# Attention in an eight-core transformer kernel: queries turned in the ring of score banks, a new order of steps, and the last two head pairs' value products taken pair by pair

## The chip, the cores and the metric

One Trainium2 chip, one program on 8 cores. Each pair of cores works on one of the 4 batches (both cores of a pair do the same work) and no data is exchanged. The metric is the device time in microseconds (us) of the slowest core.

## The reference

```python
x = x + 0.5 * L0_ffn(layernorm(x))      # masked attention over 16 heads of 8, then experts
x = x + L0_attn(layernorm(x))           # unmasked attention, 16 heads of 8
x = x + 0.5 * L0_ffn(layernorm(x))
x = x + 0.5 * L1_ffn(layernorm(x))      # sparse attention over chosen tokens
x = x + L1_attn(layernorm(x))           # four additive-attention layers
x = x + 0.5 * L1_ffn(layernorm(x))

attn = softmax(einsum('bhnd,bhmd->bhnm', q * hd ** -0.5, k))      # L0_attn; masked: where(tril) first
out  = einsum('bhnm,bhmd->bhnd', attn, v) @ w_proj + b_proj       # x: (4, 512, 128) float32
```

## The kernel before, in words

The stages run one after the other: setup, masked attention (names `mla_...`), experts, unmasked attention (`att_...`), masked attention again (the trace gives it the same names), experts, and four further stages that the change doesn't touch. All three attentions are one function, `attention`, with `causal` true or false. It holds 512 tokens as 4 tiles of 128, and goes over the 16 heads as 8 pairs `p` (two heads `j`) and 4 quads `g` (two pairs).

The steps of a pair `p`, with TensorE's lines:

- `turn_max`: the pair's queries and keys are transposed (L889, 8 transposes) into bank 0; ScalarE copies them out in three `turn_max_out` steps (L710, L721).
- `max` (8 a pair, for token tile t and head j): a score product (L917, 512 columns bf16) into one of three banks S1; VectorE takes the row's maximum (L813; in the masked stages L810). After its eighth, GpSimd writes the maxima into the query parts in four small steps (`max_rows`, L626 to L632).
- `turn_q`: the queries, now with their maxima, are transposed again (L889, 4 transposes); VectorE copies them out (`turn_q_out`, L819). In the masked stages they take an entry in a ring of three banks S2; in the unmasked stage they lie in bank 0, beside what `turn_max` writes.
- `score` (8 a pair unmasked: for key tile kt and head j; 6 masked): the product with keys as rows (L941) into the next bank of the ring S2; ScalarE writes its exponential (L732), in the masked stages GpSimd then clears what the mask hides (`select`, L643).
- `av` (4 a quad, one for each key tile): values and a column of ones times the probabilities, for the quad's four heads at once, float32, each head in its own 32 rows of the bank AV (L958). Quads 0 and 1 share one accumulation, quads 2 and 3 the other: quad 1 and 3 read the values through a window shifted by 16 columns. The last quad's products of the upper 256 tokens go to bank 7 instead. The first two quads are copied out (L737), turned (`o`, L1002) and normalised by VectorE (`o_out`, L825, L828) in the middle of the stage; `av` of quad 2 waits for that.
- `end`: after `half_ps[0]`, ScalarE copies the lower and the upper half (L741, L742), VectorE adds bank 7 to the upper (L839), TensorE turns each half (`half_turned`, L982, two transposes each), VectorE normalises (L825, L828), then L988, ScalarE L745, the projection L995, and VectorE adds to the residual (L847). In the masked stages that residual is made by GpSimd after its last `select` (L662, then four L665).

The order on each engine comes from a planner: every step gets a due time in units of one eighth of a pair (constants at L477 to L510), the steps are sorted by it, and each engine issues its own in that order. A step is called below by its name and numbers, as max(7,3,1) or score(1,0). `keep_clock` (L133) issues products that nobody reads. `wait_x_free` makes a step that writes bank 0 wait for the reader of the step before; `wait_s2_free` makes an entry of the ring wait for the reader of the entry three before.

Before, the unmasked order on TensorE has, between score(1,0) and the second av step: score(1,0) max(2,3,0) score(1,1) turn_max(4) max(2,3,1) score(1,2) max(3,0,0) score(1,3) max(3,0,1) score(1,4) max(3,1,0) **av(0,0)** score(1,5) max(3,1,1) turn_q(2) score(1,6) max(3,2,0) score(1,7) max(3,2,1) **av(0,1)**. At the end: max(7,3,1) score(6,2) av(2,2) score(6,3..5) av(2,3) turn_q(7) score(6,6..7) score(7,0..4) av(3,0) score(7,5..6) av(3,1) score(7,7) av(3,2) av(3,3). In the masked stages: av(2,2) score(7,1..4) av(3,0) score(7,5) av(3,1) av(3,3) av(3,2).

Of the kernel before, what the change touches and what calls it, by code (L numbers as in the profile page):

```python
# [17 lines left out]
P = 128  # L18
# [7 lines left out]
H = 16  # L26
# [114 lines left out]
def open_buffers(nc, ctx, k):  # L141
# [11 lines left out]
    k.centre = sb("centre", [P, P])  # L153
    k.w_qkv_in = sb("w_qkv_in", [P, 3 * D])
# [55 lines left out]
def open_attention(nc, ctx, k):  # L210
# [6 lines left out]
    k.v_ones = sb("v_ones", [P, NT, H, 48])  # L217
# [3 lines left out]
def setup(nc, k, a):  # L221

    w = k.raw
    with ExitStack() as ctx:
        take = Semaphores(nc, ctx, k)
        consts = take("consts_made")
        with Part(k) as block:
# [17 lines left out]
            def _(pool):  # L245
# [7 lines left out]
                pool.memset(k.v_ones[:, :, :, 16 + HD:17 + HD], 1.0).then_inc(k.ones_made, 1)  # L253
# [16 lines left out]

def make_masks(pool, k):
# [7 lines left out]
    pool.memset(k.q_parts[:, :, :, 51:SLOT], 0.0).then_inc(k.masks_ok, 1)  # L279

# [69 lines left out]
def attention(nc, k, name, causal, fold=None, a=None):  # L350
# [10 lines left out]
    with ExitStack() as ctx:  # L361
# [46 lines left out]
        XQ = TQ  # L408
# [15 lines left out]
        PAIRS = H // 2  # L424

# [74 lines left out]
        for g in range(QUADS):  # L500
# [3 lines left out]
            final = g == QUADS - 1  # L504
            if final:
                timed += [(e + last_av, ("av", g, kt)) for e, kt in zip(ends, key_order)]
            else:
# [21 lines left out]
        def wait_x_free(eng, x_was):  # L529
# [11 lines left out]
            elif kind == "turn_q":  # L541
                eng.wait_ge(q_sb.sem, at[0] + 1)
# [48 lines left out]
        def turned_queries(p):  # L591
            return s2_bank("turn_q", p)[:, 0:256].bitcast(BF16) if causal else XQ

        with Part(k) as block:
# [80 lines left out]
            def _(act):  # L675
# [20 lines left out]
                def values():  # L696
# [3 lines left out]
                    for t in range(NT):  # L700
                        act.mul(v_ones[:, t, :, 16:16 + HD], V[:, P * t:P * t + P].rearrange("p (h e) -> p h e", e=HD),
# [152 lines left out]
            def _(pe):  # L854
# [66 lines left out]
                def turn_q_step(b, p, x_was=None):  # L921
# [5 lines left out]
                    if causal:  # L927
                        wait_s2_free(pe, "turn_q", p)
# [1764 lines left out]
```

## Time and profile before

| what | us |
|---|---|
| median of 2 runs | 429.75 (429.72 to 429.78) |
| the profiled execution's own time | 429.88 |
| its span, slowest of 8 cores (core 5) | 428.2 |
| all cores | 427.2 to 428.2, granted clock 0.999 to 1.0 |
| first masked attention, in core 5's span | about 5 to 63 |
| unmasked attention | about 97 to 165 |
| second masked attention | about 165 to 219 |

The span runs from the first to the last instruction of a core; the profiled execution's time is 1.7 us more. All windows and starts are us from the start of core 5's span. PE is TensorE, PEld its weight loads, DVE VectorE, ACT ScalarE, POOL GpSimd.

### The profile page before, as it was taken

How to read it: one execution, taken by the hardware profiler on the slowest of the kernel's cores; microseconds unless marked ns; L12 is line 12 of the kernel's file. 1: busy time of each engine (PE TensorE's matmuls, PEld its weight loads, DVE VectorE, ACT ScalarE, POOL GpSimd, SP SyncE). 2: the span in 40 equal slices, each digit the busy share in tenths (PEclk: the TensorE clock that was granted, in tenths of full speed). 3: DMA queues.
4: the chain of work that ended last, by engine and by line, in shares of the span. 5: the costliest groups of instructions: out<-in, count | busy, mean ns of one | idle time of the engine just before them, and what ended most of it. 6: DMA issues, size and time to landing. Idle time of an engine off the chain costs nothing.

```text
span 428.2 us, 8994 instructions; the slowest of 8 cores (427.2 to 428.2 us)
## 1 busy us (share of the span) xinstructions
PE 398.6 (93%) x3022; PEld 247.6 (58%) x3022; DVE 284.0 (66%) x1073; ACT 225.1 (53%) x504; POOL 176.5 (41%) x434
## 2 busy tenths in 40 slices
PE   8789999998899999899999999998999999998896
PEld 3544455775333336354466768576788888673365
DVE  6888634348988916888343378774848484838973
ACT  2799744346798774798724344322463636250121
POOL 6786672705611122876650016102735353537000
PEclk9999999999999999999999999999999999999999
DMA  1537000000000000000006650000000000000000
GB/s 44 142 89 225 0 3 1 0 2 1 2 1 2 2 0 2 0 3 2 2 3 199 126 147 23 2 2 2 0 2 2 0 2 0 2 1 2 0 3 25
DMA packets 14174, 11.40 MB, mean 27 GB/s; under 512 B 1512, under 2 KB 13104, under 8 KB 14128
## 3 DMA queue, kind: packets, MB, share of 16 engines
q1 hardware_dynamic: 13440, 10.50, 9.1%
q8 instruction: 24, 0.39, 0.4%
q10 hardware_dynamic: 688, 0.33, 0.3%
q14 instruction: 22, 0.18, 0.2%
HBM read 10.56 MB, written 0.26 MB: 25 GB/s over the span
## 4 chain that ended last, share of the span: by engine, by line
PE 64%; DVE 16%; ACT 8%; POOL 7%; issue 3%; PEldq 1%; DVEq 0%; POOLq 0%; ACTq 0%; PEld 0%
PE bank L958 8%; PE bank L1335 6%; PE bank L133 6%; PE bank L941 6%; PE bank L1320 5%; PE bank L917 4%; DVE att_rowmax L813 3%; PE bank L2592 3%; PE bank L2628 3%; PE bank L2552 2%; PE bank L1811 2%; PE bank L889 2%; ACT mla_probs L732 2%; PE bank L1746 1%; DVE mosa_work L1593 1%
## 5 line engine op out<-in xcount | busy, mean ns | idle before, releaser
L133 PE MATMUL bank<-blank 128*128 128x512 bf16 x226 | 61.2, 382 | 4.1 <-DVE mosa_work L1593 3.3
L810 DVE CUSTOM_DVE_ANT_0 masked<-bank,mask_wide 128x512 bf16<-128x512 f32 (+3 forms) x128 | 56.0, 486 | 8.5 <-PE bank L917 7.7
L732 ACT ACTIVATE mla_probs<-bank 128x512 f32<-128x512 f32 (+1 forms) x96 | 46.1, 532 | 10.5 <-PE bank L941 9.7
L813 DVE TENSOR_REDUCE att_rowmax<-bank 128x1 f32<-128x512 f32 x64 | 40.0, 682 | 3.7 <-PE bank L917 3.7
L732 ACT ACTIVATE att_probs<-bank 128x512 f32<-128x512 f32 x64 | 34.0, 605 | 8.0 <-PE bank L941 7.8
L917 PE MATMUL bank<-attn_kT,mla_qT_max 128*128 128x512 bf16 (+3 forms) x128 | 35.1, 301 | 3.2 <-DVE mla_rowmax L810 2.3
L643 POOL TENSOR_SCALAR_AFFINE_SELECT mla_probs<-mla_probs 128x128 f32<-128x128 f32 (+1 forms) x96 | 30.6, 330 | 15.6 <-ACT mla_probs L732 14.8
L1335 PEld LDWEIGHTS bank<-expert_w,moe_hidden 128*128 128x128 f32 x256 | 30.6, 192 | 7.8 <-issue 5.7
L133 PEld LDWEIGHTS bank<-blank 128*128 128x128 bf16 x226 | 20.5, 101 | 23.0 <-DVE mosa_work L1593 7.3
L1210 ACT ACTIVATE moe_hidden<-bank 128x512 f32<-128x512 f32 x32 | 17.2, 598 | 30.0 <-PE bank L1320 29.9
L1267 DVE SCALAR_TENSOR_TENSOR y<-bank,moe_gates,y 128x128 f32<-128x128 f32 x48 | 13.5, 344 | 29.0 <-PE bank L1335 29.0
L941 PE MATMUL bank<-mla_qT,attn_kT 128*128 128x512 bf16 (+3 forms) x128 | 31.0, 302 | 1.8 <-ACT mla_probs L732 1.8
L1335 PE MATMUL bank<-expert_w,moe_hidden 128*128 128x128 f32 x256 | 31.0, 276 | 0.4 <-ACT moe_hidden L1210 0.4
L1320 PE MATMUL bank<-moe_hT,expert_w 128*128 128x512 f32 x64 | 29.9, 595 | 0.0
L721 ACT COPY attn_kT<-bank 64x512 bf16<-64x512 bf16 x42 | 24.5, 584 | 0.4
L917 PE MATMUL bank<-attn_kT,att_qT_max 128*128 128x512 bf16 x64 | 23.6, 380 | 1.1 <-DVE att_rowmax L813 0.7
L941 PE MATMUL bank<-att_qT,attn_kT 128*128 128x512 bf16 x64 | 23.8, 382 | 0.7 <-DVE att_qT L819 0.2
L958 PE MATMUL bank<-mla_probs,attn_v_ones 128*32 128x256 f32 (+3 forms) x288 | 23.1, 413 | 0.3
L889 PE MATMUL bank<-identb,attn_q_parts 128*128 128x128 bf16 x192 | 18.7, 220 | 3.6 <-DVE attn_q_parts L571 1.3
L941 PEld LDWEIGHTS bank<-mla_qT,attn_kT 128*128 128x128 bf16 x128 | 11.8, 97 | 17.7 <-ACT mla_probs L732 8.7
L917 PEld LDWEIGHTS bank<-attn_kT,mla_qT_max 128*128 128x128 bf16 x128 | 12.1, 97 | 16.4 <-DVE mla_rowmax L810 6.7
L889 PEld LDWEIGHTS bank<-identb,attn_q_parts 128*128 128x128 bf16 x192 | 12.8, 97 | 15.1 <-issue 4.0
(435 smaller groups left out, 867.1 us busy)
## 6 DMA issues: line engine op xcount, KB each, us to landing
mosa_w_qkv<-in_L_ffn_Wqkv SPq DMA_DIRECT2D x1, 1536.0 KB
expert_w<-in_L_ffn_w SPq DMA_DIRECT2D x1, 1024.0 KB, 7.9
add_wp<-in_L_attn_Wp SPq DMA_DIRECT2D x4, 256.0 KB, 6.2
add_w<-in_L_attn_W SPq DMA_DIRECT2D x4, 256.0 KB, 9.5
add_w<-in_L_attn_W SPq DMA_DIRECT2D x1, 1024.0 KB, 13.4
mosa_w_out<-in_L_ffn_Wo SPq DMA_DIRECT2D x1, 512.0 KB
add_wqk<-in_L_attn_Wq SPq DMA_DIRECT2D x1, 512.0 KB, 5.6
add_wqk<-in_L_attn_Wk SPq DMA_DIRECT2D x1, 512.0 KB, 6.3
```

What stands on the lines that cost most here:

```text
L133: pe.matmul(bank[:, :], k.blank[:, 0:P], k.blank[:, :], start=True, stop=True)
L643: pool.affine_select(out=own, in_=own, compare_op=ALU.is_ge, fill=0.0, base=0, pattern=[[0, len(kts)], [1, P]], channel_multiplier=-1).the ...
L721: ins = act.copy(kT[own, p % KEY_BUFS, i - 1, :], TK[own, :])
L732: act.activation(probs[:, g % 2, 2 * (p % 2) + j, at[kt]:at[kt] + w], s2_bank("score", p, r)[:, 0:w], ACT.Exp).then_inc(probs_sb.sem, 1)
L810: dve.tensor_tensor_reduce(k.masked[:, n % 4, 0:keys(t)], S1[n % 3][:, 0:keys(t)], k.mask_wide[:, N - keys(t):N], 1.0, NEG, ALU.add, ALU.m ...
L813: dve.tensor_reduce(row, S1[n % 3][:, 0:keys(t)], AX.X, ALU.max).then_inc(max_read.sem, 1)
L889: ins = pe.transpose(dst[:, P * t:P * t + P], parts[:, t, 2 * p:2 * p + 2, :].rearrange("p h s -> p (h s)"), k.identb[:, :])
L917: ins = pe.matmul(S1[n % 3][:, 0:keys(t)], qT_max[:, p % QUERY_BUFS, P * t:P * t + P], kT[:, p % KEY_BUFS, j, 0:keys(t)], start=True, stop ...
L941: ins = pe.matmul(out[:, col:col + w], kT[:, p % KEY_BUFS, j, P * kt:P * kt + P], qT[:, buf, p % 2, q_from(kt):N], start=True, stop=True)
L958: ins = pe.matmul(to[32 * j:32 * j + 32, lo:hi], v_ones[:, kt, 4 * g + j, 16 * (1 - g % 2):16 * (1 - g % 2) + 32], probs[:, g % 2, j, at[k ...
L1320: ins = pe.matmul(hid_bank(e, c)[:, :], w1[:, e, P * c:P * c + P], hT[:, :], start=True, stop=True)
L1335: ins = pe.matmul(dst, hidden[:, e % 2, c, P * t:P * t + P], w2[:, e, c, :], start=c == 0, stop=c == CH - 1)
```

## The change

Four things. (1) In the unmasked stage the turned queries no longer lie in bank 0: they take an entry in the ring S2, as in the masked stages, so `turn_max` and `turn_q` don't wait for each other's readers, and the ring has 72 entries rather than 64. (2) The unmasked stage gets other due times. (3) In all three attentions quad 3's four `av` steps give way to four `pair_av` steps, two for pair 6 and two for pair 7, each for one pair and two key tiles: the four 32-row groups then hold two heads times two key tiles. Pair 6's go to AV over all 512 tokens, pair 7's lower half to AV, its upper to bank 7. The values are read through windows shifted by 10 and 20 columns, so `v_ones` grows from 48 to 52 columns a head. (4) `half_turned` becomes a product with `pair_sums`, a matrix that turns and also adds the two key tiles' shares; GpSimd makes it once, in the first masked stage.

The new unmasked order on TensorE: score(1,0) max(2,3,0) score(1,1) max(2,3,1) turn_max(4) score(1,2) max(3,0,0) score(1,3) max(3,0,1) score(1,4) max(3,1,0) score(1,5) max(3,1,1) turn_q(2) score(1,6) max(3,2,0) score(1,7) **av(0,0)** max(3,2,1). The `o` step comes 3 score and 2 max steps later, and av(2,0) after score(5,7). At the end: max(7,3,1) score(6,2) av(2,1) score(6,3..5) av(2,2) turn_q(7) score(6,6..7) score(7,0..1) av(2,3) pair_av(6,0) score(7,2..6) pair_av(6,1) score(7,7) pair_av(7,0) pair_av(7,1). In the masked stages nothing moves before: av(2,2) score(7,1) pair_av(6,0) score(7,2..4) pair_av(6,1) score(7,5) pair_av(7,0) pair_av(7,1).

```diff
@@ open_buffers, open_attention, setup
+    k.pair_sums = sb("pair_sums", [P, P])
-    k.v_ones = sb("v_ones", [P, NT, H, 48])
+    k.v_ones = sb("v_ones", [P, NT, H, 52])
-                pool.memset(k.v_ones[:, :, :, 16 + HD:17 + HD], 1.0).then_inc(k.ones_made, 1)
+                pool.memset(k.v_ones[:, :, :, 20 + HD:21 + HD], 1.0).then_inc(k.ones_made, 1)
+def make_pair_sums(pool, k):
+    sums, rows = (m[:, :].rearrange("p (j c) -> p j c", c=32) for m in (k.pair_sums, k.ident))
+    pool.memset(k.pair_sums[:, :], 0.0).then_inc(k.pairs_blank, 1)
+    pool.wait_ge(k.pairs_blank, 1)
+    pool.tensor_copy(sums[:, :, 0:HD + 1], rows[:, :, 0:HD + 1]).then_inc(k.pairs_ok, 1)
+    for i in range(2):
+        own = slice(10 * i + 10, 10 * i + 11 + HD)
+        pool.tensor_tensor(sums[:, 2 * i:2 * i + 2, 16:17 + HD], rows[:, 0:2, own], rows[:, 2:4, own],
+                           ALU.add).then_inc(k.pairs_ok, 1)
@@ make_masks
     pool.memset(k.q_parts[:, :, :, 51:SLOT], 0.0).then_inc(k.masks_ok, 1)
+    make_pair_sums(pool, k)
@@ attention: the due times
+        KEY_PAIRS = (key_order[0:2], key_order[2:4])
-            av, last_av, av_step, av_out, turn_o = 4.5, 2.9, 1.5, 3.6, 6.9
+            av, last_av, av_step, av_out, turn_o = 4.5, 1.6, 1.5, 3.6, 6.9
-            first_score, score, turn_ahead, out_behind, out_step, turn_q = 12.7, 13.8, 9.0, 0.2, 0.5, 11.3
-            max_behind, q_out = 0.1, 0.4
-            av, last_av, av_step, av_out, turn_o = 2.6, 2.1, 0.9, 3.2, 6.0
+            first_score, score, turn_ahead, out_behind, out_step, turn_q = 13.0, 13.3, 8.8, 3.1, 0.6, 11.2
+            max_behind, q_out = -0.3, 0.1
+            av, last_av, av_step, av_out, turn_o = 5.3, 3.6, 1.3, 4.3, 7.5
-                timed += [(e + last_av, ("av", g, kt)) for e, kt in zip(ends, key_order)]
+        for p in (PAIRS - 2, PAIRS - 1):
+            for n, kts in enumerate(KEY_PAIRS):
+                end = 8 * p + score + max(8 * (r + 1) / R for r in range(R) if (1, kts[0]) in [c[:2] for c in rounds[r]]
+                                          or (1, kts[1]) in [c[:2] for c in rounds[r]])
+                timed.append((end + (last_av if p == PAIRS - 1 else av + av_step * n), ("pair_av", p, n)))
-        in_x = ("x_turned", "turn_max") if causal else ("x_turned", "turn_max", "turn_q")
-        in_s2 = [s for s in steps if s[0] == "score" or causal and s[0] == "turn_q"]
+        in_x = ("x_turned", "turn_max")
+        in_s2 = [s for s in steps if s[0] in ("score", "turn_q")]
-            return s2_bank("turn_q", p)[:, 0:256].bitcast(BF16) if causal else XQ
+            return s2_bank("turn_q", p)[:, 0:256].bitcast(BF16)
@@ attention: TensorE
+                def pair_av_step(b, p, n):
+                    kts, final = KEY_PAIRS[n], p == PAIRS - 1
+                    done = max(r for r in range(R) for c in rounds[r] if c[1] in kts)
+                    pe.wait_ge(ready.sem, ready(b, R * p + done + 1))
+                    w = 20 if final else 10
+                    def product(to, lo, hi, start, stop):
+                        for m, kt in enumerate(kts):
+                            own = max(lo, q_from(kt))
+                            if own >= hi:
+                                continue
+                            for j in range(2):
+                                rows = slice(64 * m + 32 * j, 64 * m + 32 * j + 32)
+                                ins = pe.matmul(to[rows, own:hi], v_ones[:, kt, 2 * p + j, 20 - w:52 - w],
+                                                probs[:, 1, 2 * (p % 2) + j, at[kt] + own - q_from(kt):at[kt] + hi - q_from(kt)],
+                                                start=start, stop=stop)
+                    if not final:
+                        product(AV, 0, N, False, False)
+                        return
+                    whole = n == (0 if causal else 1)
+                    ins = product(AV, 0, N // 2, False, whole)
+                    ...
+                    ins = product(LAST_AV, N // 2, N, n == 0, n == 1)
@@ half_turned
+                    pe.wait_ge(k.pairs_ok, 3)
-                        ins = pe.transpose(end_bank(i)[:, P * t:P * t + P], oT[:, 1, P * u:P * u + P], k.ident[:, :])
+                        ins = pe.matmul(end_bank(i)[:, P * t:P * t + P], oT[:, 1, P * u:P * u + P], k.pair_sums[:, :],
+                                        start=True, stop=True)
```

## Rows read from the trace of the kernel before

**Rows 1.** Windows of the unmasked stage: length, busy us of PE, PEld, DVE, ACT, POOL.

```profile
116.90:144.80 27.90, 27.90 (x190) 10.79 (x190) 24.16 (x42) 25.40 (x50) 4.70 (x21) 1.00 0.00 1
...
153.30:161.00 7.70, 7.16 (x76) 2.54 (x74) 0.42 (x1) 5.79 (x12) 0.51 (x2) 1.00 0.00 0
```

**Rows 2.** VectorE's timeline, unmasked stage: start us, us, line, operation, count, idle before.

```profile
104.01 6.72 DVE L813 TENSOR_REDUCE att_rowmax<-bank 128x1 f32<-128x512 f32 x11 [0.19 <-PE bank L917]
...
111.04 5.46 DVE L813 TENSOR_REDUCE att_rowmax<-bank 128x1 f32<-128x512 f32 x9
116.42 0.41 DVE L819 COPY att_qT<-bank 128x512 bf16<-128x512 bf16 x1
...
149.62 1.29 DVE L813 TENSOR_REDUCE att_rowmax<-bank 128x1 f32<-128x512 f32 x2 [0.40 <-PE bank L917]
```

**Rows 3.** GpSimd's timeline, unmasked stage: the last pair's maxima.

```profile
151.08 0.22 POOL L626 CAST attn_q_parts<-att_rowmax 128x8 bf16<-128x8 f32 x1 [5.31 <-DVE att_rowmax L813]
...
151.94 0.23 POOL L632 TENSOR_TENSOR attn_q_parts<-att_nm_rest,attn_q_parts 128x8 bf16<-128x8 f32 x1
```

**Rows 4.** TensorE's timeline, unmasked stage, middle.

```profile
116.89 0.39 PE L941 MATMUL bank<-att_qT,attn_kT 128*128 128x512 bf16 x1 [0.20 <-DVE att_qT L819]
117.12 0.38 PE L917 MATMUL bank<-attn_kT,att_qT_max 128*128 128x512 bf16 x1
...
145.36 1.06 PE L958 MATMUL bank<-att_probs,attn_v_ones 128*32 128x512 f32 x8 [0.36 <-DVE att_o L828]
146.36 0.39 PE L941 MATMUL bank<-att_qT,attn_kT 128*128 128x512 bf16 x1
```

**Rows 5.** TensorE's timeline, unmasked stage, tail.

```profile
152.91 0.40 PE L889 MATMUL bank<-identb,attn_q_parts 128*128 128x128 bf16 x4
153.14 2.93 PE L941 MATMUL bank<-att_qT,attn_kT 128*128 128x512 bf16 x7
...
158.86 1.93 PE L958 MATMUL bank<-att_probs,attn_v_ones 128*32 128x256 f32 x32
...
161.76 0.44 PE L982 MATMUL bank<-ident,att_oT 128*128 128x128 f32 x2 [0.41 <-DVE att_oT L839]
...
163.31 1.17 PE L995 MATMUL bank<-w_att_out,att_oTn 128*128 128x128 f32 x8
```

**Rows 6.** ScalarE's timeline, unmasked stage, tail.

```profile
153.56 3.54 ACT L732 ACTIVATE att_probs<-bank 128x512 f32<-128x512 f32 x7 [0.40 <-PE bank L941]
...
160.43 0.37 ACT L741 COPY att_oT<-bank 128x256 f32<-128x256 f32 x1 [0.86 <-PE bank L958]
```

**Rows 7.** TensorE's timeline, end of the second masked stage.

```profile
210.55 0.83 PE L941 MATMUL bank<-mla_qT,attn_kT 128*128 128x512 bf16 x5
...
211.99 1.07 PE L958 MATMUL bank<-mla_probs,attn_v_ones 128*32 128x256 f32 x16
212.99 0.28 PE L941 MATMUL bank<-mla_qT,attn_kT 128*128 128x256 bf16 x1
213.21 1.54 PE L958 MATMUL bank<-mla_probs,attn_v_ones 128*32 128x128 f32 x32
```

**Rows 8.** ScalarE's timeline, end of the second masked stage.

```profile
210.98 1.85 ACT L732 ACTIVATE mla_probs<-bank 128x512 f32<-128x512 f32 x4 [0.16 <-PE bank L941]
213.31 0.38 ACT L732 ACTIVATE mla_probs<-bank 128x256 f32<-128x256 f32 x1 [0.48 <-PE bank L941]
```

**Rows 9.** GpSimd's timeline, end of the second masked stage.

```profile
213.76 0.29 POOL L643 TENSOR_SCALAR_AFFINE_SELECT mla_probs<-mla_probs 128x128 f32<-128x128 f32 x1 [0.49 <-ACT mla_probs L732]
...
215.15 3.14 POOL L665 TENSOR_SCALAR y<-x,mla_mv,mla_scale 128x128 f32<-128x128 f32 x4
```

**Rows 10.** VectorE's timeline, end of the second masked stage.

```profile
218.32 0.75 DVE L847 TENSOR_TENSOR y<-bank,y 128x256 f32<-128x256 f32 x2 [1.90 <-POOL y L665]
```

**Rows 11.** GpSimd's timeline, setup and first masked stage.

```profile
1.95 2.66 POOL L251 MEMSET attn_v_ones<- 128x3072 f32 x1
...
13.55 2.40 POOL L651 TENSOR_TENSOR mla_rest<-mla_rest,mla_hi 128x512 f32<-128x512 f32 x2 [2.03 <-DVE attn_q_parts L571]
```

More of the change, by code:

```diff
@@ L153, in open_buffers @@
     k.centre = sb("centre", [P, P])
+    k.pair_sums = sb("pair_sums", [P, P])
+    k.pairs_blank, k.pairs_ok = (ctx.enter_context(nc.semaphore(n)) for n in ("pair_sums_blank", "pair_sums_made"))
     k.w_qkv_in = sb("w_qkv_in", [P, 3 * D])
@@ L700, in values @@
                     for t in range(NT):
-                        act.mul(v_ones[:, t, :, 16:16 + HD], V[:, P * t:P * t + P].rearrange("p (h e) -> p h e", e=HD),
+                        act.mul(v_ones[:, t, :, 20:20 + HD], V[:, P * t:P * t + P].rearrange("p (h e) -> p h e", e=HD),
                                 scale[:, 1, t:t + 1]).then_inc(v_sb.sem, 1)
@@ L919, in max_step, with turn_q_step @@
                     ins.then_inc(max_ps.sem, 1)
-                def turn_q_step(b, p, x_was=None):
+                def turn_q_step(b, p):
                     if p == 0:
@@ L926, in turn_q_step @@
                     pe.wait_ge(max_rows.sem, max_rows(b, p + 1))
-                    if causal:
-                        wait_s2_free(pe, "turn_q", p)
-                    else:
-                        wait_x_free(pe, x_was)
+                    wait_s2_free(pe, "turn_q", p)
                     turn(turned_queries(p), q_parts, p).then_inc(turned_q.sem, 1)
@@ L952, in av_step @@
                         pe.wait_ge(o_sb.sem, 1)
-                    if first and g == FINAL:
-                        pe.wait_ge(max_read.sem, max_read(b, 8 * PAIRS))
-                    def product(to, lo, hi, start, stop):
-                        for j in range(4):
-                            ins = pe.matmul(to[32 * j:32 * j + 32, lo:hi],
-                                            v_ones[:, kt, 4 * g + j, 16 * (1 - g % 2):16 * (1 - g % 2) + 32],
-                                            probs[:, g % 2, j, at[kt] + lo - q_from(kt):at[kt] + hi - q_from(kt)],
-                                            start=start, stop=stop)
-                        return ins
@@ L964, in av_step @@
-                    if g < FINAL:
-                        ins = product(AV, q_from(kt), N, first and g % 2 == 0, last and g % 2 == 1)
-                        if last:
-                            ins.then_inc(av_ps.sem, 1)
-                        return
-                    if q_from(kt) < N // 2:
-                        whole = kt == (1 if causal else key_order[-1])
-                        ins = product(AV, q_from(kt), N // 2, False, whole)
-                        if whole:
-                            ins.then_inc(half_ps[0], 1)
@@ L974, in av_step @@
-                    ins = product(LAST_AV, max(q_from(kt), N // 2), N, first, last)
-                    if last:
+                    w = 16 * (g % 2)
+                    for j in range(4):
+                        ins = pe.matmul(AV[32 * j:32 * j + 32, q_from(kt):N], v_ones[:, kt, 4 * g + j, 20 - w:52 - w],
+                                        probs[:, g % 2, j, at[kt]:at[kt] + N - q_from(kt)],
+                                        start=first and g % 2 == 0, stop=last and g % 2 == 1)
@@ L1025, in _ @@
                 PE_DOES.update({"x_turned": x_turned_step, "qkv": qkv_step, "turn_max": turn_max_step, "max": max_step,
-                                "turn_q": turn_q_step, "score": score_step, "av": av_step, "o": o_step,
+                                "turn_q": turn_q_step, "score": score_step, "av": av_step, "pair_av": pair_av_step, "o": o_step,
                                 "end": end})
```

16 lines of the change are left out of this document (10 added, 6 removed).

## The prediction

> **What bounds the kernel now.** I read the windows first, then the timelines of the engines around the changed steps. In the middle of the unmasked stage, 116.9 to 144.8, TensorE is busy for all of its 27.9 us, while VectorE has 24.2 and ScalarE 25.4 [rows 1]. So there nothing but TensorE's own work sets the time, and the change takes none of it away: there are as many score, max and value products as before. What can be won or lost is idle time of TensorE, in three places. Before 116.9 VectorE sets the pace: 11 row maxima back to back from 104.01, nine more from 111.04, 0.61 us each [rows 2]. At 145.36 a value product waits 0.4 us for the normalised first half [rows 4]. In the tail seven scores take 2.93 us instead of 1.5, since ScalarE needs 0.49 us for each exponential [rows 5, 6]; window 153.3 to 161.0 has 0.5 us of plain idle [rows 1]. The masked stages end otherwise: the residual add at 218.32 waits for GpSimd, which made the residual from 215.15 to 218.29 after its last select at 213.76 [rows 9, 10].
>
> Prices used: a 512-column bf16 slot 0.22 us [rows 4]; a step of value products of 512 float32 columns 1.00, from one start to the next [rows 4], and about 0.09 more between it and the bf16 slot ahead of it (an estimate: before 213.21 the 256-column slot of 212.99, 0.11 long at a 512-column one's rate, leaves 0.11 [rows 7]); two steps in a row 1.93 (32 passes of 256 columns [rows 5]); four transposes 0.23 [rows 5]; a row maximum 0.61 (5.46 / 9) [rows 2]; an exponential 0.49 ((3.54 - 0.6) / 6), starting 0.42 after its score's slot [rows 5, 6]; from the end of a pair's last maximum (150.91) to turned maxima (152.17) 1.26 [rows 2, 3].
>
> **Start of the unmasked stage: +0.5.** Score(1,0) starts at 116.89 after the query copy of 116.42 [rows 2, 4]. In both orders that copy stands behind the same 20 maxima and one earlier copy, so score(1,0) keeps its time. Before, TensorE then does 16 slots (3.5), turn_max (0.45), turn_q (0.23) and av(0,0) (1.09) without idling and reaches av(0,1) at about 122.15. After, the first value products stand behind score(1,7). Turn_q(2) needs the maxima of pair 2, four after the copy's end at 116.8: 116.8 + 4 x 0.61 + 1.26 = 120.5. Then turn_q 0.23, three slots 0.65 and the gap give av(0,0) at 121.45, done 122.45, max(3,2,1) done 122.65. The same work is complete 0.5 later. Bounds: 0, if the maxima run ahead, and 1.5, since ScalarE now does its three copies of turn_max(3) among the exponentials, 0.5 each.
>
> **The ring and bank 0: 0.** No wait of the unmasked stage before ends at a reader of bank 0 in the groups I rest on, so freeing it gains nothing that a row shows. An entry of the ring for the queries leaves scores two banks for about 1.1 us a pair (transposes 0.4, copy 0.4, latency). I put it at 0, as the two scores that follow turn_q can be issued in the two banks, and VectorE's copy is not late in the saturated stretch (3.7 of 27.9 us free [rows 1]). Bounds: 0 and, at one exponential per pair for six pairs, +2.9.
>
> **The wait for the first half: -0.3.** After the change av(2,0) comes eight score and max slots and turn_q after `o`, about 2.0 us, and VectorE takes `o_out` two maxima after it rather than after its backlog. The 0.4 us of idle at 145.36 [rows 4] go, with the switch behind them some 0.43; score(6,0) may wait 0.15 for a copy that is now behind `o_out`. Bounds: -0.43 and +0.2.
>
> **The tail of the unmasked stage: -0.35.** Count from turn_q(7), 152.91 before [rows 5]; lower-half copy of ScalarE 7.52 later, at 160.43 [rows 6]. After, one value step fewer stands ahead of turn_q(7): -1.09, and the maxima that it needs are still 0.7 early (152.17 against 152.91 [rows 3, 5]). From it, in before's clock: score(7,1) waits for the exponential of score(6,6), 153.56 + 0.60 [rows 6], so its slot is 154.21 to 154.43, as before; av(2,3) and pair_av(6,0) 0.09 + 1.93, to 156.45; the next exponential is at 156.87, and ScalarE is idle from 155.6. Then one exponential per 0.49: that of score(7,3) ends 157.95 and lets score(7,6) go; pair_av(6,1) 158.3 to 159.3; score(7,7); pair_av(7,0) at 159.6. From there it is the same 24 passes as before between 158.86 and 160.43, 1.57: 161.17, which is 0.74 later. Net -1.09 + 0.74 = -0.35. Bounds: -1.4 (all score waits of the tail gone) and +0.5.
>
> **Turning with a sum: +0.27 in the unmasked stage.** Two transposes take 0.44 (161.76 [rows 5]); L995 shows what ordinary float32 products of this size cost: 8 passes in 1.17 for four, so 4 passes, about 0.71, for two. The first half's turn is hidden behind VectorE's add; the second is on the path L839, L982, L825, L988. Bounds 0 and 0.6. The Trainium skill ("TensorE: Matmul & The Clock Gate", Terms) calls transpose mode four times faster for float32. By that the replacement would cost 0.6 rather than 0.27; the rows differ, with two passes against one, and I stay with them.
>
> **The masked stages: +0.3 and +0.35.** Up to score(7,1) at 210.55 nothing moves. Then pair_av(6,0) starts at 210.86; its selects are long done. Its two key tiles are 512 and 384 columns wide, and side by side they last as long as the wider: 1.00. Score(7,2) goes from 210.78 to 211.86, its exponential from 211.47 to 212.28. ScalarE is idle in between, and follows with score(7,3) 212.76, (7,4) 213.24, (7,5) 213.53 instead of 213.31 [rows 8]; pair_av(6,1) (0.65 with its gaps) fits ahead of score(7,5). GpSimd's selects follow at 212.94, 213.43, 213.80, 214.07; the last was at 213.76 [rows 9]. So the residual, and the add with it, come 0.3 later. TensorE: pair_av(7,0) waits for the select of score(7,3), done 213.84; from there 1.47 of the same 768 columns as before from 213.21 [rows 7]: 215.3 against 214.7, +0.65, and the turn +0.27. Behind it the second projection half had 0.5 us of slack before GpSimd's residual; 0.92 - 0.5 is 0.4. The later of the two, 0.3 to 0.4, counts in the second masked stage; the first repeats the pattern with about 0.65 slack, 0.3. Bounds for each: 0 (pair_av(6,0) hidden) and 0.9 (all of TensorE's delay).
> The Trainium skill ("TensorEngine Tiling (Array Packing)", Key Properties) says that a change of tiling mode drains the engine. The masked tail gets one more such change (three blocks of value products instead of two). The rows have it at 0.09 going in and about 0.1 coming out, and by that rule alone the masked tails lose 0.2 each even where nothing waits.
>
> **Setup: +0.2.** `v_ones` is zeroed in 2.66 us for 3072 columns [rows 11]; 3328 need 0.22 more, ahead of the barrier. Bounds 0 (another engine is last) and 0.22. `pair_sums` is four small GpSimd operations, about 1.0 us with their waits, in the 2.03 us that GpSimd idles before 13.55 [rows 11]; without that cover they would cost 1.0.
>
> **Sum.** 0.2 + 0.3 + (0.5 + 0 - 0.3 - 0.35 + 0.27) + 0.35 = +0.97. On the profiled execution's own 429.88 (span 428.2 and 1.7 around it) that is 430.85; the runs' median is 0.13 lower, so I predict 430.7 (rounded).
>
> **Rivals.**
> Cancel: the masked delays are hidden (0 each) and the rest is as above: 429.75 + 0.2 + 0.1 = 430.1, or a bit less; with the turning products also hidden 429.8. For it: 0.4 us of idle before ScalarE's 213.31 [rows 8]. Against it: pair_av(6,0) is a whole 1.0 us ahead of an exponential that had no wait.
> Faster: the order is better fed. The start loses nothing, the wait at `o` goes (-0.43), the tail wins its 1.4, the masked stages 0: 0.2 - 0.43 - 1.4 + 0.27 = -1.4, 428.4. For it: TensorE does idle in the tail [rows 1]. Against it: the tail gets its 2 us block of value products just where ScalarE has only two scores in hand.
> Slower by the ring: while the queries hold a bank, ScalarE runs dry once a pair. 0.49 x 6 = 2.9 on top of the sum: 433.6. It decides only where ScalarE or the ring is last; VectorE's copy must take longer than the two scores in flight, some 1.0 us. Against it: ScalarE has 2.5 of 27.9 us free and the masked stages run this ring already.
> Not what it says: quad 3's products are the same columns, so pair 6 is only moved; if the reordered steps have no effect at all, 429.9.
>
> **Chances.** The sum's story (429.9 to 431.7) 0.5; cancel, or no effect, 0.22; faster 0.15; slower by the ring 0.13. Half of the slower case lies inside 432.7; the faster one's 428.4 lies just inside the lower end. The range 428.3 to 432.7 leaves out about 0.15. A difference from no change can be told here from about 2%, 8.6 us, and no case reaches that: within 2% 0.98, faster 0.01, slower 0.01.
>
> **What would show it.** After: the first value step of the unmasked stage at about 121.95 (121.45, setup and the first masked stage's delay); no idle before av(2,0); ScalarE idle over 1 us between the exponentials of score(7,1) and score(7,2); L982 with 4 records a half; in the masked tails the same gap, 0.8 us, and the last select 0.3 later. Wrong would be: scores waiting for exponentials all through the middle (the ring), a masked tail whose last select has not moved, or a window of the middle with TensorE under 99%.

## The result, and the profile after

The changed kernel takes 431.01 us (median of 15 runs) against 429.88 (14 runs of the kernel before beside them): a ratio of 1.0026, 95% interval 1.0017 to 1.0035. It is slower by 1.13 us. In some executions one die ran at a granted clock of 0.93 and took about 18 us more (one of the 15, three of the 14); the ratios, and the time of ring_and_order in the table of experiments, leave these out, and without them the two medians are 431.00 and 429.83. The forecast was 430.7 and its sum +0.97. The profiled execution took 431.01, with a span of 429.3 on core 6; before it was 429.88 and 428.2 on core 5.

The length of an attention stage repeats to 0.01 to 0.05 us from core to core, that of the rest to 0.1 us, so I compare lengths, each from the row of VectorE's memset of the query parts (L781, after L797) to the end of its residual add (L847, after L863). The median over eight cores:

| stage | before | after | difference | forecast |
|---|---|---|---|---|
| start of the first masked stage | 10.35 | 10.43 | +0.08 | +0.2 |
| masked stage 1 | 52.07 | 52.39 | +0.33 | +0.3 |
| unmasked stage | 66.03 | 66.38 | +0.34 | +0.12 |
| masked stage 2 | 51.89 | 52.17 | +0.28 | +0.35 |
| from there to the end | 209.07 | 209.19 | +0.12 | 0 |

On the two slowest cores the unmasked stage began at 98.93 and 99.36, the second masked stage at 167.19 and 167.97. So 0.43 comes off a time of after in the unmasked stage, 0.78 in the second masked one, before it is set beside one of before.

TensorE's timeline of after, core 6, in the middle of the unmasked stage (start us, us, engine, line, operation, count, idle before and what ended it), for [rows 4]:

```profile
117.42 0.38 PE L954 MATMUL bank<-att_qT,attn_kT 128*128 128x512 bf16 x1 [0.61 <-ACT att_probs L748]
...
120.87 0.40 PE L905 MATMUL bank<-identb,attn_q_parts 128*128 128x128 bf16 x4 [0.24 <-POOL attn_q_parts L648]
...
121.84 1.07 PE L968 MATMUL bank<-att_probs,attn_v_ones 128*32 128x512 f32 x8
...
146.13 0.38 PE L933 MATMUL bank<-attn_kT,att_qT_max 128*128 128x512 bf16 x1
...
147.19 0.39 PE L954 MATMUL bank<-att_qT,attn_kT 128*128 128x512 bf16 x1
147.51 1.06 PE L968 MATMUL bank<-att_probs,attn_v_ones 128*32 128x512 f32 x8
```

The first value step starts at 121.84 (forecast about 121.95). The wait for the normalised first half, 0.36 in [rows 4], is gone. New is a score at 117.42 that waits 0.61 for an exponential. From the row-maximum product at 146.13, ahead of turn_q(6), to the second score behind that turn at 147.19 it takes 1.06 us. The same steps took 0.88 before:

```profile
146.58 0.38 PE L917 MATMUL bank<-attn_kT,att_qT_max 128*128 128x512 bf16 x1
...
147.46 0.38 PE L941 MATMUL bank<-att_qT,attn_kT 128*128 128x512 bf16 x1
```

The windows that answer to [rows 1] (length, then busy us of PE, PEld, DVE, ACT, POOL):

```profile
117.42:145.50 28.08, 27.68 (x186) 10.65 (x190) 23.93 (x41) 25.62 (x50) 4.57 (x21) 1.00 0.00 1
153.80:161.50 7.70, 7.18 (x64) 2.23 (x65) 0.00 (x0) 5.31 (x12) 0.11 (x1) 1.00 0.00 0
```

TensorE was busy for all of the middle before; now 0.40 of 28.08 counts as idle, 98.6% busy, where the prediction had set under 99% as a sign of being wrong. But this trace lacks four of the window's product records (186 products, 190 weight loads), and that makes 0.15 of the idle time. Core 1 lacks one, and its window, 0.11 earlier as its stage began earlier, reads

```profile
117.31:145.39 28.08, 27.84 (x189) 10.64 (x190) 23.94 (x41) 25.63 (x50) 4.58 (x21) 1.00 0.00 1
```

That is 99.1% busy. All of the 0.24 left is turn_q(2) at 120.87, which waits for the maxima of its pair, as the working for the start of the stage had it. The sign was not met.

The tail of the stage on TensorE, for [rows 5]:

```profile
152.69 0.40 PE L905 MATMUL bank<-identb,attn_q_parts 128*128 128x128 bf16 x4
152.92 0.59 PE L954 MATMUL bank<-att_qT,attn_kT 128*128 128x512 bf16 x2
153.69 0.69 PE L954 MATMUL bank<-att_qT,attn_kT 128*128 128x512 bf16 x2 [0.18 <-DVE att_qT L835]
154.31 1.07 PE L968 MATMUL bank<-att_probs,attn_v_ones 128*32 128x512 f32 x8
155.19 1.04 PE L989 MATMUL bank<-att_probs,attn_v_ones 128*32 128x512 f32 x8
156.17 0.82 PE L954 MATMUL bank<-att_qT,attn_kT 128*128 128x512 bf16 x2
157.25 0.88 PE L954 MATMUL bank<-att_qT,attn_kT 128*128 128x512 bf16 x2 [0.26 <-ACT att_probs L748]
...
161.41 0.68 PE L1012 MATMUL bank<-pair_sums,att_oT 128*128 128x128 f32 x4
```

and on ScalarE, for [rows 6]:

```profile
156.59 2.56 ACT L748 ACTIVATE att_probs<-bank 128x512 f32<-128x512 f32 x5 [1.19 <-PE bank L954]
160.94 0.37 ACT L757 COPY att_oT<-bank 128x256 f32<-128x256 f32 x1 [0.86 <-PE bank L989]
```

From turn_q(7) to the copy of the lower half it takes 160.94 - 152.69 = 8.25, before 7.52 [rows 5, 6]. A value step and pair_av(6,0) stand for 1.9 us in a row on TensorE, and ScalarE, with nothing to do, is idle for 1.19. L1012 stands where L982 was, with four records a half instead of two.

The end of the second masked stage on ScalarE and GpSimd, for [rows 8, 9]:

```profile
211.75 0.60 ACT L748 ACTIVATE mla_probs<-bank 128x512 f32<-128x512 f32 x1 [0.16 <-PE bank L954]
213.06 1.64 ACT L748 ACTIVATE mla_probs<-bank 128x512 f32<-128x512 f32 x4 [0.71 <-PE bank L954]
```

```profile
213.73 1.39 POOL L659 TENSOR_SCALAR_AFFINE_SELECT mla_probs<-mla_probs 128x256 f32<-128x256 f32 x4 [1.02 <-ACT mla_probs L748]
...
216.20 3.14 POOL L681 TENSOR_SCALAR y<-x,mla_mv,mla_scale 128x128 f32<-128x128 f32 x4
```

Pair_av(6,0) (211.65 to 212.63 on TensorE) puts 0.71 of idle into a row of exponentials that ran without one [rows 8]. The residual begins at 216.20 - 0.78 = 215.42, 0.27 later than in [rows 9]. VectorE's add, for [rows 10], comes 0.28 later (219.38 - 0.78 against 218.32):

```profile
219.38 0.76 DVE L863 TENSOR_TENSOR y<-bank,y 128x256 f32<-128x256 f32 x2 [1.47 <-POOL y L681]
```

That isn't all that the stage hands on. The chain that ended last (start us, us, what), after:

```profile
214.67 1.28 PE bank L989 x20
215.95 1.34 PE bank L1012 x8
...
219.69 1.03 PE bank L133 x4
...
224.02 0.99 PE bank L1343 x8
```

and before, in rows not shown yet:

```profile
218.19 1.03 PE bank L133 x4
...
222.84 0.97 PE bank L1312 x8
```

The expert stage's logits hang on TensorE, not on the add: 224.02 - 0.78 - 222.84 is 0.40. TensorE left the masked stage 0.72 late (219.69 - 0.78 - 218.19), and 0.32 of it went into slack on the way.

GpSimd in setup, for [rows 11]:

```profile
1.96 2.87 POOL L253 MEMSET attn_v_ones<- 128x3328 f32 x1
...
11.98 0.71 POOL L282 TENSOR_TENSOR pair_sums<-ident 128x18 f32<-128x18 f32 x2
...
13.79 2.29 POOL L667 TENSOR_TENSOR mla_rest<-mla_rest,mla_hi 128x512 f32<-128x512 f32 x2 [1.10 <-DVE attn_q_parts L587]
```

The wider memset takes 0.21 more. `pair_sums` lies in idle time of GpSimd, which was 2.03 in [rows 11] and is still 1.10.

### The profile page after: what moved, and what is told of

It is laid out like the page before. It is cut to its first block, busy times and chain, and to the rows that moved or that the text cites. A ratio compares the mean times of both kernels' runs of the same rounds, so it can differ in the third digit from the quotient of the medians.

```text
span 429.3 us, 8919 instructions; the slowest of 8 cores (428.6 to 429.3 us)
## 1 busy us (share of the span) xinstructions
PE 394.5 (92%) x2964; PEld 249.1 (58%) x3002; DVE 284.2 (66%) x1073; ACT 224.6 (52%) x504; POOL 177.6 (41%) x438
## 4 chain that ended last, share of the span: by engine, by line
PE 61%; DVE 17%; ACT 9%; POOL 7%; issue 4%; DVEq 0%; POOLq 0%; ACTq 0%
PE bank L1366 6%; PE bank L133 6%; PE bank L968 5%; PE bank L1351 5%; PE bank L954 4%; DVE att_rowmax L829 4%; PE bank L2623 3%; PE bank L2659 3%; PE bank L933 3%; ACT mla_probs L748 3%; PE bank L2583 2%; PE bank L989 2%; PE bank L1842 2%; PE bank L1777 1%; DVE mosa_work L1624 1%
## 5 line engine op out<-in xcount | busy, mean ns | idle before, releaser
L133 PE MATMUL bank<-blank 128*128 128x512 bf16 x206 | 56.5, 382 | 6.0 <-DVE mosa_work L1624 3.3
L933 PE MATMUL bank<-attn_kT,mla_qT_max 128*128 128x384 bf16 (+3 forms) x122 | 33.3, 297 | 3.7 <-DVE mla_rowmax L826 2.3
L954 PE MATMUL bank<-mla_qT,attn_kT 128*128 128x384 bf16 (+3 forms) x123 | 29.4, 299 | 2.1 <-ACT mla_probs L748 1.0
L954 PE MATMUL bank<-att_qT,attn_kT 128*128 128x512 bf16 x60 | 22.3, 382 | 1.7 <-ACT att_probs L748 0.9
L968 PE MATMUL bank<-mla_probs,attn_v_ones 128*32 128x512 f32 (+3 forms) x192 | 17.9, 444 | 0.5 <-POOL mla_probs L659 0.3
```

Of the source, the lines that this page charges most:

```text
L133: pe.matmul(bank[:, :], k.blank[:, 0:P], k.blank[:, :], start=True, stop=True)
L933: ins = pe.matmul(S1[n % 3][:, 0:keys(t)], qT_max[:, p % QUERY_BUFS, P * t:P * t + P], kT[:, p % KEY_BUFS, j, 0:keys(t)], start=True, stop ...
L954: ins = pe.matmul(out[:, col:col + w], kT[:, p % KEY_BUFS, j, P * kt:P * kt + P], qT[:, buf, p % 2, q_from(kt):N], start=True, stop=True)
L968: ins = pe.matmul(AV[32 * j:32 * j + 32, q_from(kt):N], v_ones[:, kt, 4 * g + j, 20 - w:52 - w], probs[:, g % 2, j, at[kt]:at[kt] + N - q_ ...
```

## The experiments

The table gives the median time, the ratio to the kernel before with its interval, and the stage lengths as above. They came in three sets; the kernel before was 429.88 in the second set (pairs_late, av_late_bank0, ring_order_av_early, ring_only_again) and 429.89 in the third (masked_late, best). ring_only stands in the table with its repetition, ring_only_again. Where an interval includes 1 (masked_quads, ident_product, ring_and_order, pairs_late), what is said below rests on the stage lengths, not on the times.

| kernel | us | ratio (95%) | masked 1 | unmasked | masked 2 | rest |
|---|---|---|---|---|---|---|
| before | 429.88 | | 52.07 | 66.03 | 51.89 | 209.07 |
| the change | 431.01 | 1.0026 (1.0017 to 1.0035) | 52.39 | 66.38 | 52.17 | 209.19 |
| masked_quads | 430.35 | 1.0010 (0.9997 to 1.0022) | 52.12 | 66.39 | 51.89 | 209.06 |
| ident_product | 430.05 | 1.0004 (0.9992 to 1.0016) | 52.06 | 66.32 | 51.89 | 209.06 |
| ring_only_again | 430.94 | 1.0024 (1.0014 to 1.0034) | 52.08 | 67.05 | 51.90 | 209.07 |
| ring_and_order | 429.39 | 0.9989 (0.9976 to 1.0001) | 52.07 | 65.66 | 51.89 | 209.07 |
| pairs_late | 429.58 | 0.9994 (0.9984 to 1.0005) | 51.97 | 65.92 | 51.73 | 209.17 |
| av_late_bank0 | 431.31 | 1.0035 (1.0022 to 1.0048) | 52.07 | 67.54 | 51.89 | 209.07 |
| ring_order_av_early | 431.69 | 1.0043 (1.0029 to 1.0058) | 52.08 | 67.92 | 51.89 | 209.05 |
| masked_late | 429.01 | 0.9980 (0.9971 to 0.9990) | 51.54 | 66.04 | 51.36 | 209.26 |
| best | 428.57 | 0.9968 (0.9955 to 0.9980) | 51.53 | 65.65 | 51.35 | 209.25 |

**masked_quads**: the change, with quad 3 of the masked stages as it was before.

```diff
+        quads, quad_last = (causal, 2.9)
+            elif quads:
+                timed += [(e + quad_last, ("av", g, kt)) for e, kt in zip(ends, key_order)]
-        for p in (PAIRS - 2, PAIRS - 1):
+        for p in () if quads else (PAIRS - 2, PAIRS - 1):
...
```

> The changed kernel, with quad 3 of the two masked stages again as four av steps and two transposes a half, as before the change; the unmasked stage stays as changed. Theory (pair_av(6,0) ahead of score(7,2) starves ScalarE, and the sum product adds to it): the masked stages return to their length before, 52.07 and 51.89 us from the first memset of the query parts to the last residual add, against 52.39 and 52.17 in the changed kernel, and the 0.12 us that the experts' stage after the second one lost comes back too; in all about 0.73 us less than the changed kernel, 430.3. Rival (the loss sits in the unmasked stage, in setup or in the buffers' new places): the masked stages keep 52.39 and 52.17 and the time stays at 431.0.

Both masked stages and the rest went back to before's within 0.05 us, and the unmasked stage kept the 66.39 of the change. So the pairs' products with their turn cost the first masked stage 0.27 of its 0.33, the second all of its 0.28, and the rest its 0.12.

**ident_product**: the kernel before, with the last turn as an ordinary product with the identity instead of a transpose.

```diff
-  ins = pe.transpose(end_bank(i)[:, P * t:P * t + P], oT[:, 1, P * u:P * u + P], k.ident[:, :])
+  ins = pe.matmul(end_bank(i)[:, P * t:P * t + P], oT[:, 1, P * u:P * u + P], k.ident[:, :],
+                  start=True, stop=True)
```

> The kernel before, with the two transposes of half_turned written as ordinary float32 products with the identity. Theory: two passes for one, +0.27 us in the unmasked stage only (66.03 to 66.30), hidden behind GpSimd's residual in the masked stages (52.07 and 51.89 stay); 430.15. Rival by the rule that a float32 transpose is four times faster: +0.6 or more in the unmasked stage, 430.5. Rival that it is hidden everywhere: 429.88.

The unmasked stage grew by 0.29, the masked ones by nothing. Its TensorE timeline shows the second half's turn, for the 0.44 of L982 in [rows 5]:

```profile
161.77 0.71 PE L982 MATMUL bank<-ident,att_oT 128*128 128x128 f32 x4 [0.15 <-DVE att_oT L839]
```

Two passes stand for one: 0.27 more.

**ring_only** and **ring_only_again** (the same kernel): the kernel before, with the turned queries in the ring, their due times left.

```diff
-        in_x = ("x_turned", "turn_max") if causal else ("x_turned", "turn_max", "turn_q")
-        in_s2 = [s for s in steps if s[0] == "score" or causal and s[0] == "turn_q"]
+        in_x = ("x_turned", "turn_max")
+        in_s2 = [s for s in steps if s[0] in ("score", "turn_q")]
-            return s2_bank("turn_q", p)[:, 0:256].bitcast(BF16) if causal else XQ
+            return s2_bank("turn_q", p)[:, 0:256].bitcast(BF16)
...
+                    wait_s2_free(pe, "turn_q", p)
```

> The kernel before, with the unmasked stage's turned queries in the ring of score banks and nothing else changed (same due times, same order). Theory: 0 within 0.2, 429.9, since no step waited for bank 0 and the ring has a bank to spare while VectorE copies. Rival, slower by the ring: scores wait for an exponential once a pair, 0.3 to 0.5 us each, 432 to 433.

> The kernel before with the queries in the ring and nothing else changed, once more, since the first run's profile had a disturbed die. Its undisturbed cores had an unmasked stage of 67.06 us against 66.03 before: 430.9 us in all. If that was part of the disturbance: 429.9.

The ring alone costs the unmasked stage 1.02. TensorE's timeline of the second shows where:

```profile
116.01 0.38 PE L889 MATMUL bank<-identb,attn_q_parts 128*128 128x128 bf16 x4 [0.81 <-ACT att_probs L732]
...
121.38 0.38 PE L889 MATMUL bank<-identb,attn_q_parts 128*128 128x128 bf16 x4
...
122.80 1.06 PE L955 MATMUL bank<-att_probs,attn_v_ones 128*32 128x512 f32 x8
...
134.55 0.38 PE L889 MATMUL bank<-identb,attn_q_parts 128*128 128x128 bf16 x4
...
135.97 1.07 PE L955 MATMUL bank<-att_probs,attn_v_ones 128*32 128x512 f32 x8
```

The same steps of the kernel before:

```profile
115.44 0.40 PE L889 MATMUL bank<-identb,attn_q_parts 128*128 128x128 bf16 x4 [0.28 <-POOL attn_q_parts L632]
...
121.04 0.39 PE L889 MATMUL bank<-identb,attn_q_parts 128*128 128x128 bf16 x4
...
122.22 1.06 PE L958 MATMUL bank<-att_probs,attn_v_ones 128*32 128x512 f32 x8
...
133.69 0.39 PE L889 MATMUL bank<-identb,attn_q_parts 128*128 128x128 bf16 x4
134.91 1.06 PE L958 MATMUL bank<-att_probs,attn_v_ones 128*32 128x512 f32 x8
```

Turn_q(1) waits 0.81 for an exponential, where before it waited 0.28 for its maxima, and two more places add to it: by 122.80 the delay is 0.55 (less 0.03 for the later start of the stage), by 135.97 it is 1.03. From there it stays. So the ring makes TensorE late around turn_q(1), (2) and (4), and not around the others. Only the first of the three has a wait in its row; that the other two are waits for the ring too is my reading.

**ring_and_order**: ring_only with the due times of the change too; last_av stays, and so do the quads.

```diff
-            first_score, score, turn_ahead, out_behind, out_step, turn_q = 12.7, 13.8, 9.0, 0.2, 0.5, 11.3
-            max_behind, q_out = 0.1, 0.4
-            av, last_av, av_step, av_out, turn_o = 2.6, 2.1, 0.9, 3.2, 6.0
+            first_score, score, turn_ahead, out_behind, out_step, turn_q = 13.0, 13.3, 8.8, 3.1, 0.6, 11.2
+            max_behind, q_out = -0.3, 0.1
+            av, last_av, av_step, av_out, turn_o = 5.3, 2.1, 1.3, 4.3, 7.5
```

> The kernel before, with the ring and the changed kernel's due times in the unmasked stage, but quad 3 still as four av steps (0.0 change of the masked stages, transposes kept). Theory: the start is 0.42 us later, the wait at the first half is gone (-0.43), the middle loses 0.3, and the tail has one value step less ahead of turn_q(7) and pays for it: the lower half's copy within 0.3 us of where it is before, 429.9 in all. Rival, the new order is worth something by itself and the pair products spoil it: 429.2 or less. Rival, the order by itself loses and the pair products win part of it back: 430.5 or more.

The unmasked stage takes 65.66, 0.37 less than before and 1.39 less than with the ring alone. The time, 429.39, lies between the theory's 429.9 and the first rival's 429.2: the order is worth something by itself, if less than the rival had it. So the ring with its order gains 0.37, and the pairs' products take 0.72 of the same stage: 0.29 in the turn and 0.44 ahead of it.

**pairs_late**: the change, with pair 6's products due later, behind more scores of pair 7: in the masked stages both, in the unmasked stage pair_av(6,0) alone (6.6 is the 5.3 + 1.3 that pair_av(6,1) had).

```diff
-                timed.append((end + (last_av if p == PAIRS - 1 else av + av_step * n), ("pair_av", p, n)))
+                late = ((8.4, 6.8) if causal else (8.5, 6.6))[n]
+                timed.append((end + (last_av if p == PAIRS - 1 else late), ("pair_av", p, n)))
```

> The changed kernel, with pair 6's products later: in the unmasked stage pair_av(6,0) behind score(7,4) instead of behind score(7,1), in the masked stages pair_av(6,0) behind score(7,4) and pair_av(6,1) behind score(7,5). Theory (the 2 us block ahead of score(7,2) leaves ScalarE idle, the products themselves cost nothing): unmasked, the first half's copy comes at 61.14 us from the stage's first memset instead of 61.58, the stage is 65.94 instead of 66.38; masked, the last select is back in its place of before, and of 0.33 and 0.28 only what TensorE's own tail costs stays: 52.1 and 52.1 instead of 52.39 and 52.17; in all 430.2. Rival (what costs is the form of the products, two key tiles side by side with windows shifted by 10 columns): all stages keep their length, 431.0.

Unmasked 65.92, masked 51.97 and 51.73: the unmasked stage is ring_and_order's 65.66 with the turn's 0.29 (65.95), as if the pairs' products cost nothing, and the masked ones are even shorter than before, and than the 52.1 expected. ScalarE's timeline at both ends:

```profile
152.73 2.07 ACT L749 ACTIVATE att_probs<-bank 128x512 f32<-128x512 f32 x4 [0.40 <-PE bank L955]
155.13 1.57 ACT L749 ACTIVATE att_probs<-bank 128x512 f32<-128x512 f32 x3 [0.33 <-PE bank L955]
...
210.72 1.85 ACT L749 ACTIVATE mla_probs<-bank 128x512 f32<-128x512 f32 x4 [0.16 <-PE bank L955]
212.89 0.38 ACT L749 ACTIVATE mla_probs<-bank 128x256 f32<-128x256 f32 x1 [0.32 <-PE bank L955]
```

The idle of 1.19 has become 0.33, and in the masked stage the four exponentials run as before [rows 8]. So it is the place of pair_av(6,0), ahead of score(7,2), that costs, not the products.

**av_late_bank0**: the kernel before, its value steps late, the turned queries still in bank 0.

```diff
-            av, last_av, av_step, av_out, turn_o = 2.6, 2.1, 0.9, 3.2, 6.0
+            av, last_av, av_step, av_out, turn_o = 4.8, 2.1, 1.3, 4.3, 7.5
```

> The kernel before, queries in bank 0 and all other due times kept, but the unmasked stage's value steps later by 2.2 units (av 4.8, av_step 1.3, av_out 4.3, turn_o 7.5). Theory (the gain of the new due times is the later value steps; the ring pays nothing): unmasked stage 65.1 to 65.6 us, against 66.03 before and 65.66 with ring and all new due times; 429.2. Rival (the new order works only with the ring, as turn_max and turn_q then wait for each other's readers): 66.0 or more, 429.9 or more.

My theory fell: the unmasked stage became 1.51 longer. From its waits of TensorE between 103 and 161 (us in total, times, longest):

```profile
PE bank L941 <- ACT att_probs L732: 0.7, 3, 0.3
PE bank L958 <- ACT att_probs L732: 0.5, 1, 0.5
```

Before had no such wait in this stretch. With fewer value steps among them the scores catch up with the exponentials: that is how I read it, and it covers 1.2 of the 1.51.

**ring_order_av_early**: ring_and_order with the value steps as early as about before.

```diff
-            av, last_av, av_step, av_out, turn_o = 5.3, 2.1, 1.3, 4.3, 7.5
+            av, last_av, av_step, av_out, turn_o = 3.1, 2.1, 0.9, 3.7, 6.5
```

> The kernel before with the ring and the new due times in the unmasked stage, but its value steps where they were (av 3.1 on the new score time, av_step 0.9, av_out 3.7, turn_o 6.5), quad 3 as four steps. Theory (of the 1.4 us between ring only, 67.06, and ring with the new due times, 65.66, most is the later value steps): 66.4 to 67.0. Rival (most is the turned queries' new place among scores and maxima): 65.7 to 66.0.

1.89 longer than before and 2.27 longer than ring_and_order. In its waits of TensorE, the turn of the first half now waits for ScalarE's copy:

```profile
PE bank L938 <- ACT att_probs L732: 0.6, 1, 0.6
PE bank L999 <- ACT att_oT L737: 0.6, 1, 0.6
```

Both ranges were missed. The 0.6 of L938 is also in ring_and_order and in the change (117.42), so it explains nothing here. Against ring_and_order the turn accounts for some 0.8 (it starts at 144.54, 0.99 behind the score ahead of it, where 0.22 is usual). Three scores that start late account for some 0.9 more: 122.45 behind a product of 121.95, 135.69 behind 135.19 and 149.72 behind 149.10; the row of the last names the query copy as what it waited for. The remaining 0.6 is not placed.

**masked_late**: the kernel before, with the last quad's value steps of the masked stages behind score(7,5).

```diff
-            av, last_av, av_step, av_out, turn_o = 4.5, 2.9, 1.5, 3.6, 6.9
+            av, last_av, av_step, av_out, turn_o = 4.5, 4.1, 1.5, 3.6, 6.9
```

> The kernel before, with one due time changed: last_av of the masked stages 4.1 instead of 2.9, so that quad 3's first value step stands behind score(7,5), not ahead of it. Theory (a block of value products ahead of the last scores starves ScalarE and GpSimd, whose residual ends the masked stages): the last select comes about 0.45 us earlier, TensorE's tail keeps its end, as the same products follow; masked stages 52.07 to about 51.6 and 51.89 to about 51.4 us, in all 429.0. Rival (TensorE's end is late next, with less slack than I think): 0 to -0.2 each, 429.6.

Both masked stages are 0.53 shorter; the expert stage gives 0.19 back. ScalarE's timeline, for [rows 8]:

```profile
210.50 2.13 ACT L732 ACTIVATE mla_probs<-bank 128x512 f32<-128x512 f32 x5 [0.16 <-PE bank L941]
```

and GpSimd's, for [rows 9]:

```profile
211.66 1.40 POOL L643 TENSOR_SCALAR_AFFINE_SELECT mla_probs<-mla_probs 128x256 f32<-128x256 f32 x4 [0.19 <-ACT mla_probs L732]
...
214.14 3.15 POOL L665 TENSOR_SCALAR y<-x,mla_mv,mla_scale 128x128 f32<-128x128 f32 x4
```

The last five exponentials run in a row, where the last had 0.48 of idle ahead of it [rows 8], and the selects and the residual on the path [rows 9, 10] follow them.

**best**: ring_and_order and masked_late together.

> The kernel before with the ring and the new due times in the unmasked stage, quad 3 as four steps everywhere (65.66 us there against 66.03), and last_av 4.1 in the masked stages. Theory: the two gains add up, -0.37 and -0.9: 428.5. Rival (they don't, or the masked gain is not there): 429.4.

428.57 is 1.3 us under before and 2.4 under the change. The gains add up: 0.38 in the unmasked stage and 0.53 and 0.54 in the masked ones, less 0.18 in the rest, 1.27 in all.

## Why the prediction was right, and which steps of it were not

**Setup, +0.2.** VectorE's first statistics of the first masked stage begin at 5.21, before at 5.04: +0.17, which is the longer memset. The stage's own start moved only 0.08 in the median, in a scatter of 1 us between cores (last section). The earliest core shows the cost without the scatter: it starts at 9.84 in all nine traces with the narrower `v_ones`, and at 10.07 to 10.09 in the three with the wider (the change, masked_quads, pairs_late), 0.24 later. The latest core, which makes the metric, doesn't move beyond its scatter: 10.69 to 10.83 in the nine, 10.65 to 10.84 in the three.

**The start of the unmasked stage, +0.5.** Av(0,0) starts at 121.84 - 0.43 = 121.41 in before's clock, where the working had 121.45: +0.46. The way there was not quite as told: score(1,0) comes at 117.42 - 0.43 = 116.99 after a wait for an exponential, not for the query copy.

**"The ring and bank 0: 0".** This is the step that failed. The ring alone costs 1.02, and the order that comes with it gives back 1.39. What the prediction put at 0 on the ground that two scores are in flight holds for most pairs, but not around turn_q(1), (2) and (4). The rival "slower by the ring" had the cause, a ring with a bank too few, at three places and 1.02 instead of six and 2.9. Its steps were others: at turn_q(1) it is TensorE that waits 0.81 for an exponential, while ScalarE is busy without a pause, not ScalarE that runs dry.

In the change itself turn_q(7) was to come 0.5 - 0.3 - 1.09 = 0.89 earlier than before, counted from the stage's start, and came 0.65 earlier (152.69 - 99.36 = 53.33 against 152.91 - 98.93 = 53.98). With the 0.04 won at the start, some 0.3 was lost in the middle, which nothing in the sum stood for. TensorE's rows place it. From the product ahead of turn_q(6) to the second score behind it takes 1.06 instead of 0.88, and the same steps of turn_q(4) 1.02 (133.32 to 134.34) instead of 0.89 (133.48 to 134.37): 0.31 in all, and nothing around the other turns after turn_q(2). ring_and_order shows the same delays at both places, so they come with the ring and its order, not with the pairs' products. None of them is marked as a wait in its row. That they are what is left of the ring's cost is argued from where they stand; no run has all of the new order without the ring.

**The wait for the first half, -0.3.** The 0.36 of idle is gone from the trace. Of the 0.13 that the working kept back for score(6,0), core 1 shows 0.04: it starts 0.26 behind the product ahead of it (148.40 to 148.66), not 0.22.

**The tail, -0.35.** From turn_q(7) on I had +0.74, measured 8.25 - 7.52 = +0.73; the idle of ScalarE was put at 1.27 (156.87 less 155.6) and is 1.19. The cause is shown: pairs_late takes pair_av(6,0) out of the way, and 0.46 of the stage is gone. Up to the lower half's copy, start, middle and tail were to sum to -0.15; measured +0.08 (160.94 - 99.36 against 160.43 - 98.93). The sign of that sum was wrong, by the middle.

**Turning with a sum, +0.27.** From the copy to the stage's end it is 0.27 longer (164.91 - 160.94 against 164.13 - 160.43; both adds last 0.82), and 0.29 in ident_product. For the price of it, the Trainium skill ("TensorE: Matmul & The Clock Gate", Terms) says that transpose mode is four times faster for float32. The rows don't agree: two tiles take 0.71 as products (ident_product) and 0.44 as transposes [rows 5], two records a tile against one. Four records for each of a transpose's would be eight in all, as many as L995 has in 1.17 [rows 5], so by that rule the step would cost about 0.73 (an estimate; the prediction put it at 0.6 and showed no working).

**The masked stages, +0.3 and +0.35.** Measured +0.33 and +0.28, and 0.12 more in the rest. The steps are as told: pair_av(6,0) at 210.87 in before's clock (forecast 210.86), the gap in ScalarE, GpSimd's residual 0.27 later (forecast 0.3). For the second stage I took the smaller path (0.3 to 0.4) but named the add as its end. TensorE's delay is what the expert stage feels: 0.72 at the end of the stage (the working had 0.65 + 0.27 = 0.92) and 0.40 at the logits. So the working's 0.4 is the delay that counts, reached with less delay and less slack (0.32 for 0.5) than it had. The Trainium skill ("TensorEngine Tiling (Array Packing)", Key Properties) says that a change of tiling mode drains the engine; pairs_late takes away one such change and the wait of the value block together, so no run here separates the two.

**Cancel, faster, no effect.** Cancel needed the masked delays hidden; they aren't (0.33, 0.28), though pairs_late shows that they could be. Faster needed the tail to win 1.4; it won 1.09 - 0.73 = 0.36. The order alone does win 1.39, but only from a ring that had cost 1.02. No effect is refuted by the ratio.

The sum is 0.08 + 0.33 + 0.34 + 0.28 + 0.12 = 1.15 by the medians, and 1.13 by the times. It came within 0.16 of the forecast because the masked and tail terms were right, and in part by luck: against its terms the unmasked stage is 0.22 longer, the first masked one 0.03 and the rest, for which it had no term, 0.12, while setup is 0.12 and the second masked stage 0.07 shorter.

## What to carry to other kernels

An engine that works in order and feeds a short ring is sensitive to where a long block stands, not to how long it is in total: the same 1.0 us of products cost 0.44 ahead of score(7,2) and nothing behind three more scores. Put such blocks where the slower engine still has work in hand (pairs_late), or behind the last item that it waits for (masked_late, 0.53 in each of two stages). A ring with one more user and the due times around it are one change: the ring alone cost this kernel 1.02 and late value steps alone 1.51, while the ring with all its due times won 0.37. Where an engine is saturated in the middle, don't price a new wait there at 0; ask at each step of the order if the bank's last reader is done.

## What the runs showed of the hardware

The start of the first masked stage differs by 1 us between the cores of one execution (9.84 to 10.76 in before's trace), and with it each core's span; the attention stages behind it agree to 0.05 us. In before's trace two filler products after setup take on core 0

```profile
5.49 0.59 PE L133 MATMUL bank<-blank 128*128 128x512 bf16 x2
```

and on core 5, the slowest,

```profile
6.09 1.06 PE L133 MATMUL bank<-blank 128*128 128x512 bf16 x2
```

so TensorE runs there at about half its pace. The granted clock of the stretch is given as 1.00 (2.4 GHz) all the same, as core 5's windows show (length, busy us of the five engines, granted clock):

```profile
6.10:7.20 1.10, 1.10 (x4) 0.26 (x3) 0.33 (x2) 0.61 (x2) 0.77 (x1) 1.00 0.04 9
```

The pace of these two products goes with the core's start, over all eight cores of before: 0.59 us on cores 0, 1 and 3, which start the stage at 9.84 to 9.90; 0.69 and 0.74 on cores 4 and 7, at 10.32 and 10.38; 0.97 to 1.06 on cores 2, 5 and 6, at 10.60 to 10.76. Core 6 of after, its slowest, has 1.06 in the same place. Why a core gets the full pace early or late is not settled here. It sets which core is the slowest, and so part of the metric, by up to 1 us, as much as the change itself.
